# Softmax sums over four key tiles instead of eight, two heads per GpSimd add, in a kernel of attention and depthwise convolution on eight cores

## The chip, the cores and the metric

The kernel runs on all eight cores of one Trainium2 chip. Each core takes two of the sixteen images, and the cores do not talk to each other. The metric is device time in microseconds of the slowest core. TensorE (PE) does matrix products, VectorE (DVE), ScalarE (ACT) and GpSimd (POOL) work on tiles of 128 partitions, and SyncE (SP) issues DMAs. All five run their own instruction queues in order and meet through semaphores.

## The reference

An image is 384 channels of 32x32 pixels, that is 1024 tokens. Layer 0 is attention with 12 heads of 32 over all tokens, layer 1 a depthwise 11x11 convolution; both take a group-normalised input and add to it.

```python
    x = x + _L0_conv_ref(_gn(x), L0_conv_qkv_w, L0_conv_proj_w, L0_conv_proj_b)
    x = x + _L1_conv_ref(_gn(x), L1_conv_weight_coord, L1_conv_radius, L1_conv_weights)
...
        qkv = jnp.einsum('bnc,oc->bno', xt, qkv_w)
        attn = jnp.einsum('bhnd,bhmd->bhnm', q, k) * SCALE
        attn = jax.nn.softmax(attn, axis=-1)
        out = jnp.einsum('bhnm,bhmd->bhnd', attn, v)
        out = jnp.einsum('bnc,oc->bno', out, proj_w) + proj_b
...
        out = lax.conv_general_dilated(x, kernels[:, None, :, :], window_strides=(1, 1), padding=[(pad, pad), (pad, pad)], dimension_numbers=('NCHW', 'OIHW', 'NCHW'), feature_group_count=PLANES)
```

## The kernel before

Heads go in groups of four (`HG`), three groups to an image, six groups in all on a core. For one group and one half of the queries (512 of them, a **half**, numbered x = 0 to 11) the keys come in eight tiles of 128. One key tile of one half is a **step** u, 0 to 95, and the steps make up the middle of the run, from about 77 us to 571 us. The work of step u is

- `scores(u, j)`: for each head j one matmul into `score_t` (two PSUM banks, taken in turn), then ScalarE's exponential into `probs[:, u % 3, j]`, a ring of three steps;
- `add(u)`: the exponentials of eight steps (`DEN_OF`) are added up element by element in `probsum`, of which there is one (`SUM_RING = 1`). The first of eight makes no add, the second adds two tiles of `probs`, the others add one to `probsum`. GpSimd adds three of the four heads and VectorE one; from step 88 it is two and two. Each add is 128x512;
- `pv(u - 2)`: four products with V, each 32 columns wide, into `acc_o`;
- `den(w)`: when eight tiles are summed, four matmuls of `probsum` with ones give the softmax denominators in `acc_d`. It stands in step 8w+9 (`DEN_LAG = 2`), at the end of the step.

Three waits tie these together. The first add of a new group of steps waits for `den_done` of the group before, as there is one `probsum`. An exponential of step u waits for the adds of step u - 3 of its head (`wait_summed`), as it writes over that tile of `probs`. And `den` waits for the last adds of its group.

After the last `den` of half x the denominators are copied to `rden` by ScalarE (`copy_den`), turned over by DMA, inverted by VectorE (`invert`), sent back by DMA (`den_back`) and multiplied into the result by GpSimd (`divide`, L1011). There is one `rden`, so `copy_den(x + 1)` waits for `divide(x)`. The place of the divide is `divided(x)`: step 8(x+1) + `DEN_LAG` + 3, and 4 more for odd x, where DMAs of the next group are in the way.

Beside the steps, `schedule()` spreads side jobs by hand at fractions of a step: the maxima of the scores of the next group (`smax`, a matmul L728 into one of three PSUM banks and a VectorE reduction `halfmax` L1146), its queries and keys (`qk`, L716), the second image's normalisation and values (L700), the first image's projection (L855), and from step 82 the first 20 chunks of the convolution (`weigh`, `turn`, `conv`). `weigh(c)` stands some 1.4 steps ahead of the `turn(c)` on TensorE that needs it. One order, `ORDER`, is written for all engines, and each runs its own part of it in that order.

```python
    def divided(x):
        return KT * (x + 1) + DEN_LAG + RECIP_STEPS + (PACK_STEPS if x % QC == QC - 1 and x < HALVES - 1 else 0)
...
        end = KT * (x + 1) + DEN_LAG
        place(end - 0.5, ("copy_den", x))
...
        for piece, until in zip((head[0], head[1], product, head[2], head[3], den + add), UNTIL):
```

## Time and profile before

| | us |
|---|---|
| time before, median of 2 runs | 664.16 (657.25 and 671.07) |
| the profiled execution | 656.66 |
| span of its slowest core, core 1 | 654.8 |
| spans of the eight cores | 647.5 to 654.8 |
| busy in the span: TensorE / VectorE / ScalarE / GpSimd | 585.2 / 523.2 / 290.6 / 432.0 |

The span runs from the first to the last instruction of core 1; 1.9 us lie around it. Everything the change touches lies in the steps, from 77 us to 574 us of the span. A matmul's busy time counts its latency, so that matmuls in a row overlap and a busy TensorE need not be at its peak.

### The profile page before, as it was taken

What the parts mean: (1) busy time and instruction counts of PE and PEld (TensorE: products, weight loads), DVE (VectorE), ACT (ScalarE), POOL (GpSimd) and SP (SyncE); (2) the same over time, 40 slices, a digit from 0 to 9 for tenths busy, and PEclk for the clock granted to TensorE, in tenths of its full rate; (3) what the DMA queues carried; (4) which work ended last, traced back from release to release, by engine and by line L of the source; (5) the groups of instructions that cost most, each with busy time, mean ns of one, the idle gap of its engine ahead of it and who ended that gap; (6) DMA issues with size and microseconds to landing.
All of it is one profiled execution on the core that took longest, in us unless ns stands there. A gap on an engine that the chain in (4) does not pass through costs nothing.

```text
span 654.8 us, 8913 instructions; the slowest of 8 cores (647.5 to 654.8 us)
## 1 busy us (share of the span) xinstructions
PE 585.2 (89%) x2932; PEld 360.6 (55%) x2932; DVE 523.2 (80%) x841; ACT 290.6 (44%) x526; POOL 432.0 (66%) x413
## 2 busy tenths in 40 slices
PE   0789999979899999979999888888879999998997
PEld 0577435433354435535576453333337767688997
DVE  3948999899988888696775898987968667877663
ACT  1511355556356555553455445545444555412221
POOL 4500295986949898892883954969949968806440
PEclk9979999988699999998999898997679999999999
DMA  7153470009100440008000007100000010120001
GB/s 211 40 121 73 129 162 2 12 7 205 22 17 17 96 101 14 12 19 185 2 2 17 19 1 162 32 18 16 4 1 1 7 45 17 38 92 33 24 11 65
DMA packets 19346, 33.54 MB, mean 51 GB/s; under 512 B 6820, under 2 KB 8420, under 8 KB 19300
## 3 DMA queue, kind: packets, MB, share of 16 engines
q1 hardware_dynamic: 17556, 30.62, 19.7%
q10 hardware_dynamic: 1744, 2.36, 1.1%
q8 instruction: 23, 0.38, 0.2%
q14 instruction: 23, 0.19, 0.1%
HBM read 7.78 MB, written 3.15 MB: 17 GB/s over the span
## 4 chain that ended last, share of the span: by engine, by line
PE 49%; DVE 32%; issue 10%; DMA 3%; POOL 3%; ACT 2%; SPq 0%; DVEq 0%; ACTq 0%; POOLq 0%
DVE halfmax L1146 13%; PE side L820 9%; DVE probsum L543 8%; PE score_t L751 8%; PE acc_o L766 7%; PE side L728 7%; PE side L700 4%; PE side L716 3%; PE side L855 2%; PE side L801 2%; POOL probsum L543 2%; DMA y_first<-in_x 2%; DMA rden<-kp 1%; DVE zw L586 1%; PE acc_d L820 1%
## 5 line engine op out<-in xcount | busy, mean ns | idle before, releaser
L543 POOL TENSOR_TENSOR probsum<-probsum,probs 128x512 f32<-128x512 f32 x210 | 292.9, 1425 | 11.6 <-ACT probs L921 11.6
L921 ACT ACTIVATE probs<-score_t 128x512 f32<-128x512 f32 x384 | 214.1, 598 | 190.1 <-PE score_t L751 185.4
L1146 DVE TENSOR_REDUCE halfmax<-side 128x1 f32<-128x512 f32 x384 | 244.3, 677 | 41.7 <-PE side L728 41.1
L728 PE MATMUL side<-kp,qp 96*128 96x512 f32 x384 | 161.7, 445 | 30.9 <-DVE halfmax L1146 27.1
L751 PE MATMUL score_t<-qp,kp 97*128 97x512 f32 x384 | 157.9, 451 | 3.6 <-ACT probs L921 3.6
L751 PEld LDWEIGHTS score_t<-qp,kp 97*128 97x128 f32 x384 | 75.3, 200 | 109.4 <-ACT probs L921 66.9
L728 PEld LDWEIGHTS side<-kp,qp 96*128 96x128 f32 x384 | 75.8, 198 | 85.3 <-DVE halfmax L1146 63.0
L766 PE MATMUL acc_o<-probs,v 128*32 128x512 f32 x768 | 111.0, 653 | 0.0
L543 POOL TENSOR_TENSOR probsum<-probs 128x512 f32<-128x512 f32 x35 | 48.8, 1420 | 79.8 <-ACT probs L921 45.7
L543 DVE TENSOR_TENSOR probsum<-probsum,probs 128x512 f32<-128x512 f32 x78 | 99.1, 1277 | 0.6 <-ACT probs L921 0.6
L820 PE MATMUL side<-tent_hi,stage 128*128 128x352 f32 (+6 forms) x171 | 53.8, 314 | 0.0
L820 PE MATMUL side<-tent_hi,z_lo 128*128 128x352 f32 (+6 forms) x171 | 52.2, 306 | 0.0
L820 PE MATMUL side<-tent_lo,stage 128*128 128x352 f32 (+6 forms) x171 | 51.9, 305 | 0.0
L1011 POOL TENSOR_TENSOR attn<-attn,rden 128x512 f32<-128x512 f32 x12 | 15.8, 1318 | 49.9 <-DMA rden<-kp 44.0
L1198 DVE TENSOR_TENSOR z_lo<-side,stage 128x512 fp32r<-128x512 f32 x30 | 20.6, 685 | 25.3 <-ACT stage L950 25.3
L766 PEld LDWEIGHTS acc_o<-probs,v 128*32 128x32 f32 x768 | 15.6, 110 | 33.0 <-issue 23.7
L820 PEld LDWEIGHTS side<-tent_hi,z_lo 128*128 128x128 f32 x171 | 32.3, 189 | 0.5
L820 PEld LDWEIGHTS side<-tent_hi,stage 128*128 128x128 f32 x171 | 32.3, 189 | 0.3 <-DVE z_lo L1198 0.2
L820 PEld LDWEIGHTS side<-tent_lo,stage 128*128 128x128 f32 x171 | 32.3, 189 | 0.0
L586 DVE TENSOR_SCALAR zw<-y_first,wscale,wshift 128x128 f32<-128x128 f32 x48 | 29.8, 661 | 0.0
L716 PE MATMUL side<-xn_hi,w_hi 128*128 128x512 f32 x63 | 26.3, 417 | 3.8 <-ACT xn_hi L887 3.0
L950 ACT CAST stage<-score_t 128x512 fp32r<-128x512 f32 x18 | 10.6, 587 | 40.8 <-PE score_t L801 40.8
(159 smaller groups left out, 692.4 us busy)
## 6 DMA issues: line engine op xcount, KB each, us to landing
qp<-stage SPq DMA_DIRECT2D x72, 128.0 KB, 2.4
kp<-zw SPq DMA_DIRECT2D x72, 128.0 KB, 2.4
rden<-kp SPq DMA_DIRECT2D x11, 256.0 KB
attn<-in_x SPq DMA_DIRECT2D x4, 512.0 KB, 5.3
y_first<-in_x SPq DMA_DIRECT2D x3, 512.0 KB, 8.2
out_y<-y_first SPq DMA_DIRECT2D x3, 512.0 KB, 4.9
v<-in_x SPq DMA_DIRECT2D x3, 512.0 KB, 4.7
out_y<-v SPq DMA_DIRECT2D x3, 512.0 KB, 2.6
```

The source lines that it names most:

```text
L543: e.tensor_tensor(total, before, probs[:, u % PROB_RING, j, :], ALU.add).then_inc(done, 1)
L586: e.tensor_scalar(zw[:, c % ZW_RING, :, p, :], rows, wscale[:, ct, p:p + 1], wshift[:, ct, p:p + 1], ALU.mult, ALU.add).then_inc(done, 1)
L700: mm = pe.matmul(ps[:, 0:C], xn[:, ct, t * P:(t + 1) * P], w[:, ct, 2 * C:3 * C], start=(ct == 0 and part == 0), stop=(ct == CT - 1 and pa ...
L716: mm = pe.matmul(ps[:], w[:, ct, col:col + P], xn[:, ct, q:q + QN], start=(ct == 0 and part == 0), stop=(ct == CT - 1 and part == 2))
L728: pe.matmul(ps[:], qp[0:3 * D, s, t // MT, j, t % MT * P:(t % MT + 1) * P], kp[0:3 * D, s, j, keys * QN:(keys + 1) * QN], start=True, stop ...
L751: pe.matmul(score_t[k % 2][:], kp[0:3 * D + 1, s, j, t * P:(t + 1) * P], qp[0:3 * D + 1, s, qc, j, :], start=True, stop=True).then_inc(st_ ...
L766: mm = pe.matmul(acc_o[D * j:D * j + D, :], v[:, t, h * D:(h + 1) * D], probs[:, u % PROB_RING, j, :], start=(t == 0), stop=(t == KT - 1), ...
L820: mm = pe.matmul(side[bank][:, (lo - top) * IMG:(end - top) * IMG], zp[:, c % Z_RING, r, :], tp[:, dy:dy + end - lo, :], start=(first and ...
L921: act.activation(probs[:, u % PROB_RING, j, :], score_t[k % 2][:], ACT.Exp, scale=SCALE).then_inc(exp_done, 1)
L1011: pool.tensor_tensor(part, part, rden[:], ALU.mult).then_inc(attn_ready, 1)
L1146: dve.tensor_reduce(halfmax[:, half, col, keys:keys + 1], side[BANK["smax", a, k]][:], AX.X, ALU.max).then_inc(smax_read, 1)
L1198: dve.tensor_tensor(z_lo[:, c % Z_RING], side[BANK["turn", b, c]][:].rearrange("q (y c) -> q y c", c=P), z_hi[:, c % Z_RING].bitcast(F32), ...
```

## The change

Four key tiles are summed in place of eight. A group of four steps has adds in three of them, so 72 of the 96 steps add, where 84 did. GpSimd adds two heads in one instruction of 128x1024, two instructions a step, and has all four heads; VectorE adds two single heads in the last half alone (steps 88 to 95), with GpSimd's one instruction for the other two. There are 24 `den` of four matmuls where there were 12, and each stands right behind the product with V of its step, in the middle of step 4w+6, instead of at a step's end. `DEN_LAG` is 3, which also puts `copy_den` and `divide` a step later.

```diff
-DEN_OF = 8
-DEN_LAG = 2
+DEN_OF = 4
+DEN_LAG = 3
...
         product = [("pv", done)] if 0 <= done < LAST else []
-        if product and done % KT == KT - 1:
+        if summed > 0 and summed % DEN_OF == DEN_OF - 1 or u == LAST + PV_LAG - 1:
+            product.append(("den", min(summed, LAST - 1) // DEN_OF))
+        if 0 <= done and done % KT == KT - 1:
             product.append(("copy_acc", done // KT))
-        den = [("den", min(summed, LAST - 1) // DEN_OF)] if (
-            summed > 0 and summed % DEN_OF == DEN_OF - 1 or u == LAST + PV_LAG - 1) else []
...
-        for piece, until in zip((head[0], head[1], product, head[2], head[3], den + add), UNTIL):
+        for piece, until in zip((head[0], head[1], product, head[2], head[3], add), UNTIL):
...
-def pool_heads(u):
-
-    return HG - 1 if u < DVE_ADDS_FROM else HG // 2
-
-
-DVE_ADDS_FROM = LAST - STEPS + DEN_OF
...
+def pool_parts(u):
+
+    return ((0, 2), (2, 4)) if u < DVE_ADDS_FROM else ((0, 2),)
+
+
+def dve_parts(u):
+
+    return () if u < DVE_ADDS_FROM else ((2, 3), (3, 4))
+
+
+DVE_ADDS_FROM = LAST - KT
...
-        def add_up(e, u, j, done):
-
-            total = probsum[:, u // DEN_OF % SUM_RING, j, :]
-            e.wait_ge(exp_done, u * HG + j + 1)
+        def add_up(e, u, first, end, done):
+
+            total = probsum[:, u // DEN_OF % SUM_RING, first:end, :]
+            e.wait_ge(exp_done, u * HG + end)
...
-            e.tensor_tensor(total, before, probs[:, u % PROB_RING, j, :], ALU.add).then_inc(done, 1)
+            e.tensor_tensor(total, before, probs[:, u % PROB_RING, first:end, :], ALU.add).then_inc(done, 1)
```

How this moves instructions is seen at three places.

On GpSimd, before, around steps 18 to 29: the adds of eight steps, the divide of half 1 (`attn`), then the first adds of the next eight (those that read `probs` alone and wait for `den_done`), and further on the divide of half 2.

```order
L543 TENSOR_TENSOR probsum<-probs 128x512 [waits den_done,exp_done] x3
L543 TENSOR_TENSOR probsum<-probsum,probs 128x512 [waits pool_summed,exp_done] x18
L1011 TENSOR_TENSOR attn<-attn,rden 128x512 [waits acc_copied,den_back]
L543 TENSOR_TENSOR probsum<-probs 128x512 [waits den_done,exp_done] x3
L543 TENSOR_TENSOR probsum<-probsum,probs 128x512 [waits pool_summed,exp_done] x9
L1011 TENSOR_TENSOR attn<-attn,rden 128x512 [waits acc_copied,den_back]
```

The same queue now, steps 21 to 30 (`L549` and `L1017` are the same lines, moved down by six):

```order
L549 TENSOR_TENSOR probsum<-probs 128x1024 [waits den_done,exp_done] x2
L549 TENSOR_TENSOR probsum<-probsum,probs 128x1024 [waits pool_summed,exp_done] x4
L549 TENSOR_TENSOR probsum<-probs 128x1024 [waits den_done,exp_done] x2
L1017 TENSOR_TENSOR attn<-attn,rden 128x512 [waits acc_copied,den_back]
L549 TENSOR_TENSOR probsum<-probsum,probs 128x1024 [waits pool_summed,exp_done] x4
L549 TENSOR_TENSOR probsum<-probs 128x1024 [waits den_done,exp_done] x2
L1017 TENSOR_TENSOR attn<-attn,rden 128x512 [waits acc_copied,den_back]
```

The divide of half 1 stood ahead of the adds that wait for `den_done`, and now stands behind them.

On TensorE, before, the end of step 24 and step 25, with `den(2)` (`acc_d`):

```order
L766 MATMUL acc_o<-probs,v 32x512 [waits exp_done]
L766 MATMUL acc_o<-probs,v 32x512 x3
L751 MATMUL score_t<-qp,kp 128x512 [waits exp_done]
L728 MATMUL side<-kp,qp 128x512 [waits smax_read]
L751 MATMUL score_t<-qp,kp 128x512 [waits exp_done]
L728 MATMUL side<-kp,qp 128x512 [waits smax_read]
L782 MATMUL acc_d<-probsum,ones_s 32x512 [waits den_copied,dve_summed,pool_summed]
L782 MATMUL acc_d<-probsum,ones_s 32x512 x3
L728 MATMUL side<-kp,qp 128x512 [waits smax_read]
```

TensorE now, step 26, with `den(5)`:

```order
L757 MATMUL score_t<-qp,kp 128x512 [waits exp_done] x2
L734 MATMUL side<-kp,qp 128x512 [waits smax_read]
L772 MATMUL acc_o<-probs,v 32x512 [waits exp_done]
L772 MATMUL acc_o<-probs,v 32x512 x3
L788 MATMUL acc_d<-probsum,ones_s 32x512 [waits den_copied,pool_summed]
L788 MATMUL acc_d<-probsum,ones_s 32x512 x3
L757 MATMUL score_t<-qp,kp 128x512 [waits exp_done]
```

The ones matmuls stood among products 128 wide and now follow the narrow products with V.

On ScalarE, before, around the copy of half 2's denominators (`rden`):

```order
L933 COPY attn<-acc_o 128x512 [waits xn_lo_ready,pv_done]
L921 ACTIVATE probs<-score_t 128x512 [waits pool_summed,st_full]
L921 ACTIVATE probs<-score_t 128x512 [waits dve_summed,st_full]
L940 COPY rden<-acc_d 128x512 [waits attn_ready,den_done]
L921 ACTIVATE probs<-score_t 128x512 [waits pool_summed,pv_done,st_full]
```

The same copy now:

```order
L939 COPY attn<-acc_o 128x512 [waits xn_lo_ready,pv_done]
L927 ACTIVATE probs<-score_t 128x512 [waits pool_summed,st_full] x2
L927 ACTIVATE probs<-score_t 128x512 [waits pool_summed,pv_done,st_full]
L927 ACTIVATE probs<-score_t 128x512 [waits pool_summed,st_full] x3
L946 COPY rden<-acc_d 128x512 [waits attn_ready,den_done]
L911 CAST zw<-side 128x512 [waits qk_full]
L927 ACTIVATE probs<-score_t 128x512 [waits pool_summed,pv_done,st_full]
```

The copy comes one step later. In both it waits for `attn_ready`, the divide of half 1, and the exponentials of the next step are queued behind it.

## Rows read from the trace of the kernel before

**Rows 1.** The page: engine totals, then granted clock in 40 slices

```profile
PE 585.2 (89%) x2932; PEld 360.6 (55%) x2932; DVE 523.2 (80%) x841; ACT 290.6 (44%) x526; POOL 432.0 (66%) x413
...
PEclk9979999988699999998999898997679999999999
```

**Rows 2.** Stretches of one half: busy us (count) of PE, PEld, DVE, ACT, POOL, then clock

```profile
80.75:116.85 36.10, 33.90 (x162) 16.40 (x161) 33.15 (x60) 18.91 (x36) 27.12 (x21) 1.00 0.35 81
116.85:156.82 39.97, 35.88 (x158) 17.17 (x157) 39.34 (x56) 22.03 (x42) 31.29 (x23) 0.91 0.25 53
...
196.73:230.92 34.19, 33.17 (x160) 16.35 (x159) 29.77 (x46) 21.20 (x39) 30.84 (x24) 1.00 0.27 60
...
406.47:440.35 33.88, 29.57 (x139) 12.52 (x138) 33.23 (x49) 17.73 (x33) 28.35 (x21) 1.00 0.19 40
440.35:487.70 47.35, 39.05 (x143) 16.03 (x142) 37.44 (x55) 21.48 (x39) 37.27 (x36) 0.75 0.04 7
487.70:534.26 46.56, 45.37 (x304) 33.64 (x303) 31.27 (x47) 24.47 (x46) 40.87 (x55) 1.00 0.07 19
```

**Rows 3.** Waits in 80 to 574 us: total us, times, longest

```profile
PEld side L728 <- DVE halfmax L1146: 57.0, 87, 2.8
...
POOL probsum L543 <- PE acc_d L782: 34.1, 6, 14.0
...
PE side L728 <- DVE halfmax L1146: 26.5, 41, 2.4
...
ACT rden L940 <- POOL attn L1011: 8.4, 3, 3.6
...
DVE probsum L543 <- PE acc_d L782: 2.2, 3, 1.5
```

**Rows 4.** The page's groups: adds and maxima (xcount, busy us, mean ns)

```profile
L543 POOL TENSOR_TENSOR probsum<-probsum,probs 128x512 f32<-128x512 f32 x210 | 292.9, 1425 | 11.6 <-ACT probs L921 11.6
...
L1146 DVE TENSOR_REDUCE halfmax<-side 128x1 f32<-128x512 f32 x384 | 244.3, 677 | 41.7 <-PE side L728 41.1
...
L543 DVE TENSOR_TENSOR probsum<-probsum,probs 128x512 f32<-128x512 f32 x78 | 99.1, 1277 | 0.6 <-ACT probs L921 0.6
...
L1011 POOL TENSOR_TENSOR attn<-attn,rden 128x512 f32<-128x512 f32 x12 | 15.8, 1318 | 49.9 <-DMA rden<-kp 44.0
```

**Rows 5.** Line L543: duration ns min/median/max of one add

```profile
L543 POOL TENSOR_TENSOR probsum<-probsum,probs x210: 1258/1283/1791, 81.3 to 569.0; 128x512 f32<-128x512 f32 x105
L543 DVE TENSOR_TENSOR probsum<-probsum,probs x78: 669/1250/1851, 84.8 to 569.6; 128x512 f32<-128x512 f32 x78
```

**Rows 6.** GpSimd, by form: its longer two-input instructions

```profile
L1019 POOL TENSOR_TENSOR w_lo<-probs,w_hi 128x1920 fp32r<-128x1920 f32 x1 | 4.3, 4337 | 0.0
...
L1025 POOL TENSOR_TENSOR wproj_lo<-probs,wproj_hi 128x1152 fp32r<-128x1152 f32 x1 | 2.6, 2634 | 0.0
```

**Rows 7.** In order of time (start, us), around `den` and a copy of denominators

```profile
263.52 0.40 PE L716 MATMUL side<-xn_hi,w_lo 128*128 128x512 f32 x1
...
263.75 0.39 PE L716 MATMUL side<-xn_lo,w_hi 128*128 128x512 f32 x1
...
263.98 0.39 PE L728 MATMUL side<-kp,qp 96*128 96x512 f32 x1
...
264.30 1.07 PE L782 MATMUL acc_d<-probsum,ones_s 128*32 128x512 f32 x8
264.75 1.27 POOL L1011 TENSOR_TENSOR attn<-attn,rden 128x512 f32<-128x512 f32 x1 [5.43 <-DMA rden<-kp]
265.30 0.19 PEld L728 LDWEIGHTS side<-kp,qp 96*128 96x128 f32 x1 [0.84 <-issue]
...
266.12 0.59 ACT L940 COPY rden<-acc_d 128x512 f32<-128x512 f32 x1 [1.94 <-POOL attn L1011]
```

**Rows 8.** In order of time, 473 to 481 us: VectorE, then TensorE

```profile
473.61 2.67 DVE L586 TENSOR_SCALAR zw<-y_first,wscale,wshift 128x128 f32<-128x128 f32 x2
...
477.62 0.50 PE L728 MATMUL side<-kp,qp 96*128 96x512 f32 x1 [1.93 <-DVE halfmax L1146]
...
480.82 1.94 PE L766 MATMUL acc_o<-probs,v 128*32 128x512 f32 x8
```

**Rows 9.** By form: VectorE's weighing of chunks beside GpSimd's adds, and after them

```profile
L586 DVE TENSOR_SCALAR zw<-y_first,wscale,wshift 128x128 f32<-128x128 f32 x48 | 29.8, 661 | 0.0
...
L586 DVE TENSOR_SCALAR zw<-v,wscale,wshift 128x128 f32<-128x128 f32 x48 | 14.1, 340 | 0.0
```

More of the change, by code:

```diff
@@ L316 @@
 CONV_BEFORE = {bank: [t for t, _ in tiles if BANK[t] == bank][-1] for bank, _ in WINDOWS[0]}
-def pool_heads(u):
-    return HG - 1 if u < DVE_ADDS_FROM else HG // 2
-DVE_ADDS_FROM = LAST - STEPS + DEN_OF
-POOL_ADDS = [sum(pool_heads(t) for t in range(u) if t % DEN_OF) for u in range(LAST + 1)]
-DVE_ADDS = [sum(HG - pool_heads(t) for t in range(u) if t % DEN_OF) for u in range(LAST + 1)]
+def pool_parts(u):
[3 more added lines that the diff above has]
+DVE_ADDS_FROM = LAST - KT
+POOL_ADDS = [sum(len(pool_parts(t)) for t in range(u) if t % DEN_OF) for u in range(LAST + 1)]
+DVE_ADDS = [sum(len(dve_parts(t)) for t in range(u) if t % DEN_OF) for u in range(LAST + 1)]
 ATTN_PARTS = [job[1:] for job in ORDER if job[0] == "attn_hi"]
@@ L523, in wait_summed @@
             u += u % DEN_OF == 0
-            heads = pool_heads(u)
-            if j < heads:
-                e.wait_ge(pool_summed, POOL_ADDS[u] + j + 1)
-            else:
-                e.wait_ge(dve_summed, DVE_ADDS[u] + j - heads + 1)
-        def add_up(e, u, j, done):
-            total = probsum[:, u // DEN_OF % SUM_RING, j, :]
-            e.wait_ge(exp_done, u * HG + j + 1)
+            for i, (first, end) in enumerate(pool_parts(u)):
+                if first <= j < end:
+                    e.wait_ge(pool_summed, POOL_ADDS[u] + i + 1)
+            for i, (first, end) in enumerate(dve_parts(u)):
+                if first <= j < end:
+                    e.wait_ge(dve_summed, DVE_ADDS[u] + i + 1)
+        def add_up(e, u, first, end, done):
+            total = probsum[:, u // DEN_OF % SUM_RING, first:end, :]
+            e.wait_ge(exp_done, u * HG + end)
             if u % DEN_OF == 1:
@@ L537, in add_up @@
                     e.wait_ge(den_done, u // DEN_OF - SUM_RING + 1)
-                before = probs[:, (u - 1) % PROB_RING, j, :]
+                before = probs[:, (u - 1) % PROB_RING, first:end, :]
             else:
-                wait_summed(e, u - 1, j)
+                wait_summed(e, u - 1, first)
                 before = total
-            e.tensor_tensor(total, before, probs[:, u % PROB_RING, j, :], ALU.add).then_inc(done, 1)
+            e.tensor_tensor(total, before, probs[:, u % PROB_RING, first:end, :], ALU.add).then_inc(done, 1)
         def raw_x(b, ct):
@@ L774, in den @@
                 t, last = w % per_half, DEN_OF * w + DEN_OF - 1
-                for j in {pool_heads(last) - 1, HG - 1}:
+                for j in (1, HG - 1):
                     wait_summed(pe, last, j)
@@ L999, in add @@
             def add(u):
-                for j in range(pool_heads(u)):
-                    add_up(pool, u, j, pool_summed)
+                for first, end in pool_parts(u):
+                    add_up(pool, u, first, end, pool_summed)
             def divide(x):
@@ L1213, in add @@
             def add(u):
-                for j in range(pool_heads(u), HG):
-                    add_up(dve, u, j, dve_summed)
+                for first, end in dve_parts(u):
+                    add_up(dve, u, first, end, dve_summed)
             def split_attn(b, qc, g):
```

## Prediction

> **What bounds the kernel now.** I read the page first [rows 1]: TensorE is busy for 89% of the span and VectorE for 80%, and neither number says which of them sets the pace. So I cut the steps into twelve stretches, one for each half, from the start of one half's first product with V to the next, and set TensorE's work in each against its length. Two 128x512 matmuls in a row start 0.23 us apart, and four narrow matmuls (eight records) take 1.0 us, with 0.1 us lost on each side, 1.2 us in all [rows 7]. A half has nine such sets, 72 records. The half from 196.73 us thus holds (160 - 72) x 0.23 + 9 x 1.2 = 31.0 us of work in 34.2 us [rows 2]; the one from 406.47 us (139 - 72) x 0.23 + 10.8 = 26.2 in 33.9; the one from 440.35 us 27 in 47.4. Doing this for all twelve, with the shorter matmuls of the values and the convolution at their length, leaves a slack of about 5, 9, 10, 3, 5, 11, 0, 11, 8, 21, 4 and 3 us, 90 us of the 493.
>
> What fills the slack? VectorE was busy for 39.3 of 40.0 us in the second half and 33.2 of 33.9 in the ninth [rows 2], and TensorE waits for its maxima: 26.5 us with nothing running, in 41 places, and 57.0 us at the weight loads, in 87, part of which lies under a matmul that is still running [rows 3]. Where it waits, a product with V then takes 1.94 us for 1.07: the clock has fallen to its lower level [rows 8], and the tenth half has a granted clock of 0.75 [rows 2]. The halves with the small slack are those where VectorE has the least work or TensorE the most. So the steps are bound by TensorE, and in six or seven halves by VectorE on top of it. GpSimd waits 34.1 us for `den` and 44.0 us for the denominators' DMA [rows 3, 4], so it runs ahead.
>
> **What leaves VectorE.** 91 adds become 12, all in the last half. At a mean of 1277 ns [rows 4] about 79 x 1.25 = 99 us go. Five of the twelve slacks are 3 to 5 us or less; I take 4 us as what remains when VectorE is no longer in the way. The excess over 4 is 1 + 5 + 6 + 0 + 1 + 7 + 0 + 7 + 4 + 17 = 48 us. Not all of it can be had, since GpSimd sets a new floor (next part): in the ninth and tenth halves it stops the gain at about 1 and 6 us instead of 4 and 17. That leaves **-34 us**. Bounds: -20, if half the waits turn into waits for ScalarE's exponentials, and -48 with the clock kept up.
>
> **What GpSimd does.** 245 adds of 512 become 138 of 1024 elements. No 1024 add is in the trace. Nearest are two-input instructions of 1152 elements at 2634 ns and 1920 at 4337 [rows 6]: 2.2 ns an element and some 80 ns fixed, so 1024 takes 2.35 us; two single adds undisturbed take 2 x 1.28 = 2.57, and two at the worst 2 x 1.79 = 3.58 [rows 5]. I take 2.4 us, near the first, because the mean of 1425 ns against a median of 1283 [rows 4, 5] is time lost to VectorE's adds, which are gone. Then GpSimd's adds take 138 x 2.4 = 331 us for 342 before: two heads in one instruction save next to nothing.
>
> The new form is a loop: a group's first add waits for the `den` before, six adds follow, and `den` waits for them. One turn is 6 x 2.4 + 1.0 for `den` + some 0.3 for two hand-overs = 15.7 us, 17.0 with a divide (1.28, every other turn). Four steps at the best pace of the trace (33.9 / 8 = 4.24 us) are 17.0 us. So the loop just fits, and a half cannot go below about 33 us; 4 steps are 20.5 us on the mean. Within a turn the ring of three fits too: the exponential of head 2 one step after `den` needs an add that ends 4.9 us after `den`, about when its score is there.
>
> **More ones matmuls.** 12 sets among wide matmuls at 1.2 us become 24 behind the products with V, where the switch between wide and narrow is paid already: 24 x 1.0 - 12 x 1.2 = +9.6 us on TensorE. In halves where GpSimd is the floor some is hidden: **+9 us**, bounds +4 and +14 (if each still pays 1.2). The 0.1 us on either side of a set is what [rows 7] shows for the switch.
>
> **A wait that is added.** `copy_den(x+1)` on ScalarE waits for `divide(x)`. For odd x that divide now stands in GpSimd's queue behind the first adds of a group, and these wait for `den(2x+3)`, the very one whose result the copy is to take. From the end of that `den`: 4.9 us for two adds, 1.3 for the divide, 0.6 for the copy [rows 7], and then the first exponential of the next step, 0.6: 7.5 us. TensorE gets from `den` to the score that needs it in a step less `den`, 4.0 to 4.3 us. It stands 3.3 us, for x = 1, 3, 5, 7, 9: 16.5 us. Before, the same copy waited 8.4 us in three places, because the DMA was late [rows 3, 7]; a step more now covers that DMA. I take half of those 8.4 as TensorE's loss, and 2 us in the five for slack that the halves had anyway: **+10 us**, bounds 0 (the copy late, nothing behind it late) and +25 (each stall also drops the clock for a product with V and its neighbours).
>
> **The convolution beside the last steps.** From step 82 `weigh(c)` is queued on GpSimd behind adds of 4.8 us a step, once in four steps behind a wait for `den` as well; three adds took 3.8 before. It is needed 1.4 steps later. By my count chunks 5 to 11 come 0.5 to 0.7 step late, once: **+3.5 us**. In steps 89 and 93 VectorE's adds wait for a `den` half a step away, with turned chunks behind them: within the same term's bounds, 0 to +8.
>
> **Longer GpSimd instructions beside VectorE.** A VectorE add takes 669 ns at best and 1851 at most, and the difference, 1.18 us, is nearly one GpSimd add; a weighing of 128 elements has a mean of 661 ns beside the adds and 340 after them [rows 5, 9]. So VectorE waits for the GpSimd instruction in progress to end, and that now lasts 2.4 us. VectorE keeps 24 such instructions of 512 elements and 48 weighings in the steps, which wait 0.2 to 0.5 us each: doubled, some 24 us more against the 99 that go. Four chunks are weighed while maxima still run, where [rows 8] shows the cost: two weighings of 2.67 us, a wait of 1.93, a lower clock. **+3 us**, bounds 0 and +10. The maxima, read from PSUM, stay at 677 ns beside all this [rows 4]. The Trainium skill (SBUF — State Buffer, Who interferes with whom) states that GpSimd and VectorE take a shared pair of ports under an exclusive lock for a whole instruction, and that `tensor_reduce` never contends on this chip. The trace agrees, with 1.18 us and 677 ns; by the rule alone the worst wait is a whole new instruction, which the third rival prices.
>
> **Sum.** 654.8 - 34 + 9 + 10 + 3.5 + 3 = 646.3 us of span, and 1.9 around it: **648 us** for the profiled execution of 656.66. Of the two timed runs of before, the one of 657.25 agrees with it; the median of 664.16 is pulled up by the other. I forecast against 657. A measurement here tells 2% (13 us) from no change, so 643.5 and 670 are the marks.
>
> **Rivals.**
>
> *VectorE was the larger brake.* The whole excess of 48 us goes and the clock stays up, since most of its drops follow waits for VectorE; the copies cost 5 us, the chunks and the lock nothing: 654.8 - 48 + 9 + 5 + 1.9 = 623 at the most, about 632 with a part of the loop's floor. For it: VectorE at 98% in two halves. Against: the ninth half, with a clock of 1.00, ran at 4.24 us a step already, and GpSimd's loop stops it there.
>
> *GpSimd's loop becomes the pace.* If a 1024 add takes T, the 24 turns take 24 x (6T + 1.3 + 0.64) us, and the stalls behind the copies grow by 2 x (T - 2.4) each. With TensorE's mean after the change, (493 - 34 + 9) / 24 = 19.5 us, the loop decides from T = 2.9 us. At T = 3.1 the turns take 493 and the stalls 23 us: 654.8 - 493 + 493 + 23 = 678, with what surrounds them 680 us, slower by 3.5%. For it: the worst single adds give 3.58, and one `probsum` leaves no way to run ahead. Against: [rows 6].
>
> *It doesn't bring the relief.* The waits for maxima turn into waits for exponentials, as scores have two banks only and TensorE already waits there: -20 in place of -34, so 662 us. The lock rule alone, with every wait doubled on the path, would give +10 for +3 and so 655.
>
> **How the numbers follow.** The forecast's own case, 640 to 655 us, has 0.5. The larger brake has 0.25, at 632. No relief or a costlier lock has 0.15, at 655 to 665, and the loop as the pace 0.1, at 680. Faster than 643.5: 0.25 and a fifth of the forecast's case, 0.35. Slower than 670: 0.1 and a little of the third, 0.12. The rest, 0.53, is within 2%. The range of 8 in 10 is 628 to 666.
>
> **What the profile after would show.** The 1024 adds at a median near 2.35 us, 132 + 6 of them, with waits for `acc_d` in most turns and hardly one for the denominators' DMA. TensorE's waits for maxima at 57.0 us falling under 20. Ones matmuls in sets of eight records directly behind `acc_o`, 1.0 us each. ScalarE's copy to `rden` waiting for GpSimd's divide five times, 3 to 4 us each, and the next exponentials late behind it. VectorE some 80 us less busy. I am wrong if the adds take 2.9 us or more, if the waits for maxima stay, or if TensorE waits for `probsum` at `den`.

## The result: 6.4% slower, and the profile after

The changed kernel takes 700.11 us (median of 11 runs, 696.04 to 714.47); the kernel before takes 657.75 us beside it (10 runs). The ratio is **1.064**, with a 95% interval of 1.060 to 1.068, or 42 us on a kernel of 654. The forecast was 648 us and its upper end 666. Disturbed runs, in which cores were granted a lower clock than usual and took longer, are left out of every ratio. A time of 700 us lies beyond every case that was given a chance: the highest was the loop as the pace, at 680.

The page of the changed kernel, slowest core, the lines that answer [rows 1]:

```profile
span 694.2 us, 8747 instructions; the slowest of 8 cores (685.2 to 694.2 us)
...
PE 594.1 (86%) x3028; PEld 368.1 (53%) x3028; DVE 480.2 (69%) x762; ACT 290.1 (42%) x526; POOL 418.8 (60%) x306
...
PEclk9989999977989999979999898996759999999999
```

TensorE is busy 8.9 us longer, as forecast, and the span is 39.4 us longer, so some 30 us are new standing. Twelve of the 39 fall into the tenth half, which took 59.5 us for 47.4 [rows 2], at a granted clock of 0.72 for 0.75 (us; PE, PEld, DVE, ACT, POOL busy; clock):

```profile
458.10:517.60 59.50, 37.38 (x151) 16.30 (x150) 40.39 (x49) 20.39 (x37) 36.03 (x27) 0.72 0.04 8
```

VectorE is 43 us less busy, where 80 were forecast; most of what is missing is in the rows below. The waits in 80 to 610 us answer [rows 3] (us, times, longest):

```profile
ACT probs L927 <- PE score_t L757: 199.9, 141, 9.1
POOL probsum L549 <- PE acc_d L788: 155.2, 23, 16.0
DVE halfmax L1152 <- PE side L734: 84.7, 89, 3.7
...
PEld side L734 <- DVE halfmax L1152: 57.6, 36, 8.8
...
PE side L734 <- DVE halfmax L1152: 44.4, 25, 8.4
...
ACT rden L946 <- POOL attn L1017: 19.6, 5, 4.6
ACT probs L927 <- POOL probsum L549: 17.7, 18, 1.7
PE score_t L757 <- ACT probs L927: 15.6, 9, 4.0
```

Three things have changed, and one has not. TensorE's weight loads wait for maxima as long as before (57.6 us for 57.0), where the prediction had said under 20 and had named this as a sign of being wrong. TensorE itself stands longer for maxima (44.4 us for 26.5), in fewer places (25 for 41), with a longest of 8.4 us for 2.4. ScalarE's copy of the denominators waits for the divide five times, 19.6 us for 8.4 in three. And GpSimd stands still for the ones sets for 155.2 us, where it was 34.1. The page's groups for GpSimd's adds, for [rows 4], and the durations of VectorE's attention remainders, line L1229 (L1223 before):

```profile
L549 POOL TENSOR_TENSOR probsum<-probs 128x1024 f32<-128x1024 f32 x46 | 110.1, 2413 | 201.3 <-PE acc_d L788 155.2
L549 POOL TENSOR_TENSOR probsum<-probsum,probs 128x1024 f32<-128x1024 f32 x92 | 219.0, 2408 | 0.0
```

```profile
L1229 DVE TENSOR_TENSOR w_lo<-attn,z_lo x6: 622/675/9299, 297.1 to 387.4; 128x512 fp32r<-128x512 f32 x6
L1229 DVE TENSOR_TENSOR xn_lo<-attn,xn_hi x6: 674/1458/7581, 405.8 to 618.0; 128x512 fp32r<-128x512 f32 x6
```

The wide add costs the 2.4 us that were forecast. But one subtraction of 0.68 us took 9.30. In order of time, VectorE and then GpSimd at that place:

```profile
294.75 1.29 DVE L1152 TENSOR_REDUCE halfmax<-side 128x1 f32<-128x512 f32 x2 [0.49 <-PE side L734]
297.08 9.30 DVE L1229 TENSOR_TENSOR w_lo<-attn,z_lo 128x512 fp32r<-128x512 f32 x1 [1.05 <-ACT z_lo L974]
306.30 0.68 DVE L1152 TENSOR_REDUCE halfmax<-side 128x1 f32<-128x512 f32 x1
...
295.32 1.26 POOL L1017 TENSOR_TENSOR attn<-attn,rden 128x512 f32<-128x512 f32 x1
296.55 9.28 POOL L549 TENSOR_TENSOR probsum<-probsum,probs 128x1024 f32<-128x1024 f32 x4
...
307.03 0.80 PE L734 MATMUL side<-kp,qp 96*128 96x512 f32 x1 [7.81 <-DVE halfmax L1152]
```

The subtraction, issued in the first of four adds, ends 0.55 us after the fourth. It waited not for the instruction in progress alone, which is the most that [rows 5] show, but for three more behind it. The maxima stood behind it, and TensorE for 7.81 us behind them. Six instructions of VectorE between SBUF tiles took far longer than one wide add would explain (9.3, 7.6, 5.5, 4.8, 4.8 and 3.9 us). They make some 32 us in which VectorE counts as busy and waits.

The other stall, at the end of an odd half (GpSimd, ScalarE, TensorE in order of time):

```profile
195.52 4.71 POOL L549 TENSOR_TENSOR probsum<-probs 128x1024 f32<-128x1024 f32 x2 [3.76 <-PE acc_d L788]
...
200.18 1.26 POOL L1017 TENSOR_TENSOR attn<-attn,rden 128x512 f32<-128x512 f32 x1
201.40 4.67 POOL L549 TENSOR_TENSOR probsum<-probsum,probs 128x1024 f32<-128x1024 f32 x2
201.53 0.59 ACT L946 COPY rden<-acc_d 128x512 f32<-128x512 f32 x1 [4.63 <-POOL attn L1017]
...
203.16 0.79 PE L757 MATMUL score_t<-qp,kp 97*128 97x512 f32 x1 [4.05 <-ACT probs L927]
```

This is the queue of the prediction: `den`, two adds, the divide, the copy, the exponential, the score. It adds one cast between the copy and the exponential, and TensorE stands 4.05 us where 3.3 were worked out.

### The profile page after: what moved, and what is told of

The parts are those of the page before. It is cut to its first block, busy times and chain, and to the rows that moved or that the text cites. A ratio compares the mean times of both kernels' runs of the same rounds, so it can differ in the third digit from the quotient of the medians.

```text
span 694.2 us, 8747 instructions; the slowest of 8 cores (685.2 to 694.2 us)
## 1 busy us (share of the span) xinstructions
PE 594.1 (86%) x3028; PEld 368.1 (53%) x3028; DVE 480.2 (69%) x762; ACT 290.1 (42%) x526; POOL 418.8 (60%) x306
## 4 chain that ended last, share of the span: by engine, by line
PE 60%; DVE 21%; issue 10%; POOL 5%; ACT 2%; DMA 1%; SPq 0%; ACTq 0%; POOLq 0%; DVEq 0%
PE score_t L757 11%; PE acc_o L772 11%; PE side L734 9%; PE side L826 8%; DVE halfmax L1152 6%; PE side L722 4%; PE side L706 4%; PE acc_d L788 3%; POOL probsum L549 3%; DVE xn_lo L1229 2%; PE side L807 2%; DVE zw L592 2%; PE side L861 2%; DVE xn_lo L1129 1%; DMA y_first<-in_x 1%
## 5 line engine op out<-in xcount | busy, mean ns | idle before, releaser
L549 POOL TENSOR_TENSOR probsum<-probs 128x1024 f32<-128x1024 f32 x46 | 110.1, 2413 | 201.3 <-PE acc_d L788 155.2
L549 POOL TENSOR_TENSOR probsum<-probsum,probs 128x1024 f32<-128x1024 f32 x92 | 219.0, 2408 | 0.0
L734 PE MATMUL side<-kp,qp 96*128 96x512 f32 x384 | 154.0, 434 | 46.9 <-DVE halfmax L1152 44.9
L757 PE MATMUL score_t<-qp,kp 97*128 97x512 f32 x384 | 165.1, 462 | 16.3 <-ACT probs L927 16.1
L592 DVE TENSOR_SCALAR zw<-y_first,wscale,wshift 128x128 f32<-128x128 f32 x48 | 34.6, 761 | 0.0
L772 PEld LDWEIGHTS acc_o<-probs,v 128*32 128x32 f32 x768 | 15.7, 112 | 35.0 <-issue 20.3
L788 PE MATMUL acc_d<-probsum,ones_s 128*32 128x512 f32 x192 | 26.7, 629 | 1.0 <-POOL probsum L549 1.0
L722 PE MATMUL side<-xn_lo,w_hi 128*128 128x512 f32 x63 | 26.2, 417 | 0.0
```

Source lines behind the costliest of these rows:

```text
L549: e.tensor_tensor(total, before, probs[:, u % PROB_RING, first:end, :], ALU.add).then_inc(done, 1)
L592: e.tensor_scalar(zw[:, c % ZW_RING, :, p, :], rows, wscale[:, ct, p:p + 1], wshift[:, ct, p:p + 1], ALU.mult, ALU.add).then_inc(done, 1)
L722: mm = pe.matmul(ps[:], w[:, ct, col:col + P], xn[:, ct, q:q + QN], start=(ct == 0 and part == 0), stop=(ct == CT - 1 and part == 2))
L734: pe.matmul(ps[:], qp[0:3 * D, s, t // MT, j, t % MT * P:(t % MT + 1) * P], kp[0:3 * D, s, j, keys * QN:(keys + 1) * QN], start=True, stop ...
L757: pe.matmul(score_t[k % 2][:], kp[0:3 * D + 1, s, j, t * P:(t + 1) * P], qp[0:3 * D + 1, s, qc, j, :], start=True, stop=True).then_inc(st_ ...
L772: mm = pe.matmul(acc_o[D * j:D * j + D, :], v[:, t, h * D:(h + 1) * D], probs[:, u % PROB_RING, j, :], start=(t == 0), stop=(t == KT - 1), ...
```

## The experiments

Thirteen variants of the kernel and two kernels for the port alone. They ran on other chips than the comparison above, where before took 653.6 to 654.0 us (662.4 on the last); ratios are to before on the same chip. A difference of two ratios is uncertain by 2 to 4 us.

**1. Is it the width of an add?**

```diff
-    return ((0, 2), (2, 4)) if u < DVE_ADDS_FROM else ((0, 2),)
+    return ((0, 1), (1, 2), (2, 3), (3, 4)) if u < DVE_ADDS_FROM else ((0, 1), (1, 2))
```

> The changed kernel with GpSimd's adds one head wide again (four of 128x512 a step in place of two of 128x1024); four key tiles a sum, the late divides and the ones matmuls behind the products stay. Theory A (a VectorE instruction with its operands in SBUF that meets a run of 1024-wide GpSimd adds waits for several of them, not for one): with 512-wide adds no VectorE instruction should take over 2.0 us where four took 4.8 to 9.3 us, TensorE's waits for maxima fall from 44 us idle to under 25, and the time falls by 20 to 35 us, to 665 to 680. Rival B (the late divides and the turn of the sum are what costs): the copy of the denominators still waits some 4 us five times, and the time stays within 8 us of 700.

Measured: 699.26 us, ratio 1.068 (1.064 to 1.072). Theory A is refuted, and Rival B's time came: adds of half the width lose as much, and VectorE's long waits are as long, now past seven adds more than the one in progress:

```profile
295.31 10.35 DVE L1229 TENSOR_TENSOR w_lo<-attn,z_lo 128x512 fp32r<-128x512 f32 x1 [0.86 <-ACT z_lo L974]
```

In the changed kernel the width is neither the harm nor a gain.

**2. What are the late divides worth?** `divided(x)` is 8(x+1) + `DEN_LAG` + 3 + `PACK_STEPS` for odd x: it was 9 steps behind the half and is 10 in the change, since `DEN_LAG` went from 2 to 3. This puts it back to 9, ahead of the adds that wait for `den`; its inversion and its DMAs move with it.

```diff
-PACK_STEPS = 4
+PACK_STEPS = 3
```

> The changed kernel with the divides of odd halves (and the inversion, its DMAs and the split behind it) one step earlier, so that they stand ahead of the first adds of a group in GpSimd's queue. Rival B: the five waits of the denominators' copy for the divide, 19.6 us in all, fall under 6 us and the time by 15 to 25 us, to 675 to 685. Theory A alone: the copy's waits go as well, but the long VectorE instructions stay where GpSimd has adds in a row, and the time falls by no more than 8 us beyond what the copies give back; if the long ones sat only behind a late divide, which makes GpSimd's adds queue up, they go too and the time falls by 30 or more.

Measured: 676.94 us, ratio 1.035 (1.032 to 1.038), as Rival B expected. ScalarE's wait for the divide is gone from the list of waits. One step of place is worth 2.9%, **19 us by the ratios** (22 against run 1 on the same chip). TensorE's stands for exponentials fell from 15.6 to 2.8 us and those for maxima from 44.4 to 37.8, which is 19 us together. The long VectorE waits remain, with 9.3 and 9.1 us. The waits, 80 to 590 us:

```profile
POOL probsum L549 <- PE acc_d L788: 119.4, 22, 15.3
...
PEld side L734 <- DVE halfmax L1152: 49.6, 32, 9.6
...
PE side L734 <- DVE halfmax L1152: 37.8, 19, 9.2
...
PE score_t L757 <- ACT probs L927: 2.8, 5, 0.8
```

**3. The wide add in the kernel before.** Sums over eight tiles, sets at the end of the step, VectorE keeps its head; only heads 0 and 1 share an add.

```diff
+    return ((0, 2), (2, 3)) if u < DVE_ADDS_FROM else ((0, 2),)
```

> The kernel before with one thing changed: GpSimd adds heads 0 and 1 in one instruction of 128x1024 and head 2 in one of 128x512 (from step 88 one of 1024), VectorE keeps head 3. Eight key tiles a sum, den and divide as before. Theory A: VectorE's 78 adds, which waited for one GpSimd add at most (1851 ns), now wait for a mean of 2 us or more and some over 4 us, and the kernel is slower than 657 by 20 us or more. Rival (width only sets the longest single wait, 2.4 us): the mean of VectorE's adds goes from 1277 to about 1600 ns, 25 us more of VectorE in 91 adds, and the kernel takes 660 to 672.

Measured: 678.03 us (668.68 to 687.68) against 653.96. Without the disturbed ones 668.68 and 676.70 are left, too far apart for a ratio: some 15 to 23 us slower. TensorE stood 37.7 us for maxima, in 34 places, at the longest 5.2 us (26.5, 41 and 2.4 before), and one of VectorE's own adds took 6.46 us, past three GpSimd instructions more than the one in progress. The mean of VectorE's 78 adds was 1304 ns for 1277, so both expectations missed: the mean hardly rose, but a few waits are long. Beside VectorE's adds the width does harm; in run 1, where VectorE has hardly any, it did none.

**4. The port by itself.** GpSimd adds in a row; VectorE's add of 128x512 is released after two of them (after one of the widest).

> Not the attention: a small kernel whose GpSimd runs adds in a row (operands in SBUF) while one VectorE add of 128x512, all its own tiles in SBUF, is released when two of them are done (after the first of three for the widest). Four rounds of eight cases: 12 adds of 512 with no wait between them, with a wait on the add two back, and four back; 8 of 768; 6 of 1024 with no wait, two back, one back; 3 of 2048. The output is the input copied. Theory A: with 512-wide adds VectorE's add takes under 2.0 us, with 1024 and no wait or a wait two back it takes 5 us or more, up to the end of the run. Rival (the lock goes over at the end of the instruction in progress): under 2.0 us at 512, under 3.1 us at 1024, under 5.3 us at 2048.

Measured, VectorE's adds of one round, beside GpSimd adds of 512 (three times), 768, 1024 (three times) and 2048 elements:

```profile
16.43 1.66 DVE L86 TENSOR_TENSOR result<-mine,other 128x512 f32<-128x512 f32 x1 [14.49 <-POOL total L74]
31.61 1.73 DVE L86 TENSOR_TENSOR result<-mine,other 128x512 f32<-128x512 f32 x1 [13.52 <-POOL total L74]
46.86 1.73 DVE L86 TENSOR_TENSOR result<-mine,other 128x512 f32<-128x512 f32 x1 [13.52 <-POOL total L74]
63.19 2.27 DVE L86 TENSOR_TENSOR result<-mine,other 128x512 f32<-128x512 f32 x1 [14.60 <-POOL total L74]
78.96 2.81 DVE L86 TENSOR_TENSOR result<-mine,other 128x512 f32<-128x512 f32 x1 [13.49 <-POOL total L74]
93.36 2.81 DVE L86 TENSOR_TENSOR result<-mine,other 128x512 f32<-128x512 f32 x1 [11.60 <-POOL total L74]
107.89 0.69 DVE L86 TENSOR_TENSOR result<-mine,other 128x512 f32<-128x512 f32 x1 [11.72 <-POOL total L74]
122.70 4.96 DVE L86 TENSOR_TENSOR result<-mine,other 128x512 f32<-128x512 f32 x1 [14.11 <-POOL total L74]
```

Each waits for one GpSimd instruction and no more, as the rival has it; where GpSimd has to wait for its own last add (the seventh), VectorE doesn't wait at all. The Trainium skill (SBUF — State Buffer, Who interferes with whom) states an exclusive lock for a whole instruction. These rows agree, with 0.98 us on top of 0.68 for an add of 512 and 4.28 for 2048. The 9.30 us in the kernel are more than that, past three instructions that started after VectorE's; there the measurement decides.

**5. Does the length of GpSimd's run decide?** The same kernel for the port, with longer runs and other moments of release.

> No attention here: VectorE's add of 128x512 by itself (0.68 us when nothing runs beside it) against runs of GpSimd adds of 128x512 (20 in a row) or 128x1024 (12 in a row), each waiting for the add two before it as in the kernel. What varies is how many GpSimd adds of the run are done when VectorE's add is released. In the changed kernel nearly all of VectorE's instructions that were passed over by several GpSimd adds came when GpSimd had been running for over 6 us (6.4 to 11.4) and VectorE had done nothing between SBUF tiles in that time; of some 160 that came sooner four were. Theory A: that time is what decides. Then 512 wide released after 2 or 4 adds (2.6, 5.2 us) takes 1.7 us and after 6 or 9 adds over 5 us; 1024 wide released after 1 or 2 takes 2.8 us, after 3, 4 or 6 (7.2 us and more) over 5 us; released after 6 with a VectorE add of one element after 4 it takes 2.8 us again, with that one after 2 it is long. With a one-element GpSimd add behind each wide one it may get in there. Theory B: the waits past several adds come from something else in the kernel (what ScalarE or the transfers do at that time, the semaphores waited for); then every form here stays at 1.7 and 2.8 us.

Measured: all 48 of VectorE's long adds took 1.66 to 2.95 us, so Theory A is refuted. Released 14 us into an unbroken run of 1024 adds it still got in at the next boundary:

```profile
L94 DVE TENSOR_TENSOR result<-mine,other x48: 1656/2810/2953, 17.6 to 1307.8; 128x512 f32<-128x512 f32 x48
```

**6. The new denominators alone.** Sums over four, sets behind the products, heads split as before, sets two steps behind.

```diff
-DEN_LAG = 3
+DEN_LAG = 2
...
+    return ((0, 1), (1, 2), (2, 3)) if u < DVE_ADDS_FROM else ((0, 1), (1, 2))
...
+    return ((3, 4),) if u < DVE_ADDS_FROM else ((2, 3), (3, 4))
```

> The kernel before with the new denominators alone: sums over four key tiles, their ones matmuls behind the products with V, 24 sets in place of 12; the heads stay split as before, GpSimd three and VectorE one, each add of 128x512. (The sets come two steps behind the sum's last tile, not three, since VectorE's own add would otherwise stand ahead of a set that it waits for.) GpSimd has 9 adds in four steps in place of 21 in eight. Theory A (the fourth head and the wide add are what costs, beyond the late divides): the ones matmuls cost 6 to 9 us, GpSimd's smaller load gives some back: 650 to 662 us, no VectorE instruction over 3 us. Theory B (the sum over four tiles is itself the harm, because GpSimd stands still until a set is done, up to 16 us, and then works through a long run in which VectorE is passed over and divides come late): 670 us and more, with VectorE instructions over 4 us and ScalarE waiting for a divide at its copies about five times.

Measured: 663.57 us, ratio 1.016 (1.012 to 1.019), **10 us**, and no VectorE instruction over 2 us on line L1229: 1853 ns at most, and 1871 on any of the eight cores. Nearly Theory A, whose range ended at 662: the sum over four costs these 10 us and none of the long waits.

**7 and 8. An earlier divide where the divide isn't late.** `PACK_STEPS` 3 in the kernel of run 6, and in the kernel before.

```diff
-PACK_STEPS = 4
+PACK_STEPS = 3
```

> The same kernel (sums over four tiles, heads split as before) with the divide of the odd halves placed three steps behind instead of four, as in the run that took 23 us off the changed kernel. If the late divides are what the sum over four tiles costs, this is 10 us or more under the run without it, and no copy waits for a divide. If the smaller GpSimd load already brings the divides in time, the two are within 4 us.

> The kernel before, with only the divide of the odd halves one step earlier. ScalarE waited three times for such a divide, 8.4 us in all. If these waits stand on the path, 646 to 650 us against 654; if GpSimd's adds behind the earlier divide, or its wait for the inverted denominators, take it back, within 2 us of before.

Measured: 666.11 us, ratio 1.019 (1.015 to 1.022), and 658.00, ratio 1.006 (1.004 to 1.008). Neither gains; before loses 0.6%, which neither case expected. ScalarE's waits for the divide, 8.4 us [rows 3], are gone from before too, but TensorE's stands for maxima rose from 26.5 to 32.0 us and GpSimd's for the sets from 34.1 to 58.7. So moving the divide won nothing; what the 8.4 us cost by themselves stays open. The 19 us belong to the step that carried the divide behind two waiting adds.

**9. The sets two steps behind.** One line of the changed kernel; all four heads stay on GpSimd, wide. By `divided(x)` it puts the divide of odd halves back to 9 steps too, as in run 2; unlike run 2, it also puts the divides of even halves and all copies of denominators a step earlier.

```diff
-DEN_LAG = 3
+DEN_LAG = 2
```

> The changed kernel with each ones set two steps behind its sum's last tile, not three. GpSimd, which may not begin the next sum before the set has read the last, stood 155 us for the sets; it begins a step earlier, and its divides come earlier too. Theory A (GpSimd's stand and the long run of adds behind it make the divides late and pass VectorE over): 675 to 688 us, copy waits for a divide under 10 us. Theory B (a set two steps behind finds GpSimd's last add not done, and now TensorE waits): PE or its weight loads wait for probsum by 10 us and more, no gain, 695 to 710 us.

Measured: 663.97 us, ratio **1.014** (1.010 to 1.019). 33 of the 42 us are gone, more than either theory allowed. The waits in 80 to 574 us:

```profile
POOL probsum L549 <- PE acc_d L788: 49.1, 12, 6.6
...
PEld side L734 <- DVE halfmax L1152: 33.9, 39, 2.7
...
PE side L734 <- DVE halfmax L1152: 22.3, 22, 2.0
...
PEld acc_d L788 <- POOL probsum L549: 6.2, 4, 3.0
```

On this core, the slowest, TensorE's longest stand for a maximum is 2.0 us again, but not on all: on four others a remainder of L1229 took 8.2 to 8.5 us, and TensorE stood 7.0 to 7.3 us for a maximum. So the passing over became rarer and did not go. GpSimd stands 49.1 us in place of 155.2. The price, weight loads that wait for the sum, is 6.2 us in four places. Against run 2, whose odd divides stand in the same step, the lag with what moves along is worth 2.1%: **14 us**.

**10. Both.** `DEN_LAG` 2 and `PACK_STEPS` 3.

> Both: the sets two steps behind and the divide of the odd halves three steps behind. Against the run with VectorE's head kept (666.1 us, the same lag and the same divide) this one differs only in the last head going to GpSimd and in the adds being 1024 wide. If GpSimd's stand for the sets was all that made the fourth head dear, 664 to 668 us; if the fourth head itself makes it so, 673 to 680 us.

Measured: 663.03 us, ratio 1.015 (1.010 to 1.020), within a microsecond of run 9. Against run 7 (666.1 us, one head on VectorE) it is no slower: with the shorter lag, GpSimd's fourth head costs nothing. One remainder took 8.14 us here, and TensorE stood 32.1 us for maxima where run 9 has 22.3, at the same time: the sum of such stands does not give the price by itself.

**11. VectorE's remainders moved to GpSimd,** in the kernel of run 2.

```diff
+            def attn_rest(b, qc, g):
+                pool.wait_ge(attn_hi_ready, ATTN_PARTS.index((b, qc, g)) + 1)
...
+                pool.tensor_tensor(attn_part(b, qc, g, True), attn_half(qc, g), attn_part(b, qc, g, False).bitcast(F32),
```

> The changed kernel with the divide of the odd halves three steps behind (676.9 us), and with the twelve attention remainders per core (attn minus its rounded part, 128x512, between SBUF tiles) on GpSimd in place of VectorE. These were VectorE's longest instructions (9.3, 9.1 and 5.5 us, each past up to four GpSimd adds). Theory A: the waits of VectorE past several adds are part of the loss; with them away PE waits less for maxima (38.0 us before) and the run comes to 664 to 670 us, although GpSimd works 15 us more. Theory B: they cost nothing, because TensorE had other work or because GpSimd's own lateness sets the time; then 677 us or more.

Measured: 669.64 us, ratio 1.023 (1.020 to 1.027), 1.2% or 8 us less than run 2, although GpSimd has 12 instructions more. TensorE's stands for maxima fell from 37.8 to 18.9 us. This fits Theory A: VectorE's being passed over did cost time. VectorE also has twelve instructions less, some 8 us of work; that this gave the gain is unlikely, as 66 adds less gained 1 us from run 6 to run 9, but it isn't excluded. How much of the 14 us of the lag it is was not tried.

**12. The place of the sets alone,** in the kernel before.

```diff
         product = [("pv", done)] if 0 <= done < LAST else []
+        if summed > 0 and summed % DEN_OF == DEN_OF - 1 or u == LAST + PV_LAG - 1:
+            product.append(("den", min(summed, LAST - 1) // DEN_OF))
...
-        for piece, until in zip((head[0], head[1], product, head[2], head[3], den + add), UNTIL):
+        for piece, until in zip((head[0], head[1], product, head[2], head[3], add), UNTIL):
```

> The kernel before with its 12 ones sets behind the products with V, in place of the end of the step; sums over eight tiles, heads split as before. The kernel with the denominators of four alone was 10 us slower than before. Theory A: that is the price of 12 more sets (96 more ones matmuls, estimated at 9 us); then moving alone is within 3 us of 653.7. Theory B: half or more of it comes from the new place, where TensorE or the weight load waits for a sum not ready; then 658 us or more here, with waits of PE for probsum.

Measured: 659.95 us, ratio 1.008 (1.005 to 1.011), 5 us. By this, of the 10 us of run 6 half is the place, and half twelve more sets with all that comes with them. That is Theory B, but not by its reason: TensorE and its weight loads waited 2.2 us for `probsum`.

**13 to 15. What stays, and where the relief is.** The first edit is in the kernel before, the second in the kernels of runs 9 and 6.

```diff
-    return HG - 1 if u < DVE_ADDS_FROM else HG // 2
+    return ((0, 2), (2, 4)) if u < DVE_ADDS_FROM else ((0, 2),)
```

```diff
-        for piece, until in zip((head[0], head[1], product, head[2], head[3], add), UNTIL):
+        for piece, until in zip((head[0], head[1], product, head[2], head[3], den + add), UNTIL):
```

> The kernel before (sums over eight tiles, sets at the end of the step, two steps behind), with VectorE's head given to GpSimd as well, two heads to an add of 1024: GpSimd has 14 adds of 2.35 us in eight steps, some 33 us in a stretch of about 40, and VectorE's adds go but for the last half. It is the predicted relief of VectorE alone. Theory A (the relief is worth what was forecast, and only the lag took it back): 620 to 640 us. Theory B (TensorE is busy 585 to 592 us whatever VectorE does, and a maximum that comes sooner only moves the wait to another line): 650 to 665 us, with GpSimd's divides late at the copies.

> The changed kernel with the sets two steps behind (664.0 us), and at the end of the step as in the kernel before. In the kernel before the move behind the products cost 6 us. Theory A: the place costs as much here, 656 to 660 us. Theory B: here the earlier place lets GpSimd begin its next sum sooner, which is worth more than it costs; then 664 to 672 us.

> The kernel before with sums over four tiles alone: 24 sets at the end of the step, two steps behind, heads split as before. Theory A: twelve more sets cost about 4 us, the rest of the 10 was their place; 656 to 660 us. Theory B: 12 more sets cost the 9 us estimated from their matmuls, 661 to 664 us. Theory C: GpSimd's and VectorE's seventh fewer adds pay for them, 650 to 655 us.

Measured: 678.30 us, ratio 1.034 (1.025 to 1.042), for the fourth head in before; 663.57, ratio 1.014 (1.001 to 1.026), for the kernel of run 9 with its sets at the end; 671.13, ratio 1.019 (1.005 to 1.033), for the kernel of run 6 with its sets at the end. The last two can't be told from runs 9 and 6, with intervals of 8 and 9 us on either side: the place that cost 5 us in before is not seen to cost anything here. In the last, with adds of 512 and the heads split, one of VectorE's adds took 7.98 us on one core. The first is clear, and beyond both theories. VectorE's relief in the kernel before, with GpSimd's adds taking 33 us a half, is a loss of 22 us, and again TensorE's waits for maxima are few and long, with a remainder of 10.97 us:

```profile
PEld side L734 <- DVE halfmax L1152: 52.9, 39, 10.0
...
PE side L734 <- DVE halfmax L1152: 34.4, 12, 9.7
```

**The account,** from the ratios, in us of a kernel of 654:

| step | compared | us |
|---|---|---|
| sets behind the products | 12 to before | +5 |
| sums over four, 24 sets | 6 to 12 | +5 |
| the fourth head on GpSimd, adds of 1024 | 9 to 6 | -1 |
| sets three steps behind, not two, with copies and even divides | 2 to 9 | +14 |
| and the odd divides a step later | changed to 2 | +19 |
| sum | changed to before | +42 |

Each kernel is compared with the next, so the rows add up to the whole by construction. Another order would share them out otherwise: with sums over eight the fourth head costs 22 us. No variant was faster than before.

## Why the prediction was wrong

**The step that failed is "What leaves VectorE", -34 us.** Run 9 has run 6's denominators and lag and 66 of VectorE's adds less, and is as fast: the term is worth -1 us, give or take 4. (The adds are wide too; by run 1 that costs nothing where VectorE has hardly any.) The step from "VectorE has less to do" to "TensorE stands less" is what failed. TensorE's waits for maxima in run 6, to be set beside those of run 9:

```profile
PEld side L734 <- DVE halfmax L1152: 50.3, 81, 2.3
...
PE side L734 <- DVE halfmax L1152: 24.0, 37, 1.8
```

The weight loads wait 16 us less in run 9 (33.9). TensorE itself stands 22.3 us for 24.0, and over the eight cores 20 to 26 us for 21 to 24. In its span TensorE was idle for 68.8 us in run 6 and 70.9 in run 9. Two stretches of run 6 and the same two of run 9, the first half and the eighth (us; PE, PEld, DVE, ACT, POOL busy; clock), show what became of it:

```profile
80.40:117.70 37.30, 34.59 (x173) 16.87 (x172) 33.07 (x58) 19.30 (x36) 22.27 (x18) 1.00 0.33 78
363.50:408.50 45.00, 41.61 (x200) 22.52 (x199) 37.17 (x65) 22.15 (x41) 25.40 (x19) 0.96 0.19 43
```

```profile
79.40:113.30 33.90, 33.27 (x169) 17.01 (x168) 25.58 (x52) 19.23 (x36) 26.68 (x13) 1.00 0.37 86
355.30:407.20 51.90, 44.44 (x197) 24.52 (x196) 39.22 (x59) 22.06 (x41) 27.23 (x13) 0.87 0.17 37
```

In the first half the relief is there: 37.3 us becomes 33.9. In the eighth 6.9 us are lost again. VectorE has its six adds less and is busy 2 us more, because one remainder took 5.92 us, waiting for three GpSimd adds; the granted clock fell from 0.96 to 0.87. The prediction took the slack of a half for time that VectorE would set free. Over the whole run VectorE's adds take 80 us less (94.4 to 14.3), but VectorE is only 36 us less busy (498.3 to 462.7): its other instructions between SBUF tiles wait longer beside the wide adds, the 48 weighings of chunks alone 32.9 us for 20.6. And VectorE's waits for TensorE's maxima matmuls rose from 51.7 us to 85.3: it is idler, and TensorE not faster. Of the rivals, "It doesn't bring the relief" came nearest, with 0.15, but stopped at 662 us, and not by its mechanism: weight loads of scores waited 60.0 us for exponentials in run 9 and 57.6 in run 6. What fills TensorE's slack in place of the maxima is not shown beyond these rows. (Six of the twelve slacks are 5 us or less, not five; the sum does not change by it.)

**"A wait that is added", +10 us, was mis-sized: 19.** Place and count (five) are as forecast, the length nearly (19.6 us in all, 4.6 at the longest, for 3 to 4), and the working gave 16.5. It was then cut by 4.2, half of what the same copies had waited before, and by 2 for slack. Run 8 took the old waits away and won nothing, so no run supports the offset. The bound of +25 held.

**The longer lag was never costed as a term.** The change has each set a step later, and the prediction read this as cover for the denominators' DMA. With one `probsum`, GpSimd cannot begin a sum until the set before has read it; a step later for the set is a step of standing in each of 24 turns. The loop was priced at 15.7 us a turn from `den` to `den`, with the time from the last add to its `den` left out as two hand-overs of 0.3 us. GpSimd stood 155.2 us there, in 23 places, up to 16.0. The lag, with the copies and even divides that move with it, cost +14 us. What follows such a stand is a run of four to six adds without a gap, and in such runs VectorE was passed over. That the 14 us come by this way is argued; run 11 supports it for a part.

**"Longer GpSimd instructions beside VectorE", +3 us, had the wrong worst case.** The sum let a VectorE instruction wait for one GpSimd instruction, 2.4 us at most, which is what runs 4 and 5 show of the port alone. In the kernel the worst were 9.30 and 7.58 us. What these waits cost is within the 14 and 19 us above and wasn't separated. The row that speaks against the limit was in the trace of before, on a core that the prediction didn't read; slowest-core rows [rows 5] end at 1851 ns, and core 5 has

```profile
L543 DVE TENSOR_TENSOR probsum<-probsum,probs x78: 669/1255/5514, 84.4 to 568.7; 128x512 f32<-128x512 f32 x78
```

**Right:** the ones matmuls. They run in sets behind `acc_o`, and 9 us was forecast for what measures 10, though by run 12 half of the 10 comes from the place alone, and the prediction had counted the place as a saving of 0.2 us a set; so far the number is luck. Right too the 1024 add at 2.4 us, so that the rival of a loop as the pace did not come to pass by its own condition (2.9 us an add). Nor is that rival's 680 us to be credited: GpSimd was 60% busy, and stood because it was told to wait. The term of the convolution, +3.5 us, was not tried by itself.

**What stays open** is why VectorE is passed over by several GpSimd instructions in some places and not in others. It isn't the width (run 1), nor the length of GpSimd's run (run 5), nor a property of the port with a VectorE and a GpSimd add alone (runs 4 and 5). Nor does it need the longer lag (run 9's other cores), or VectorE's adds to be gone (7.98 us in run 15, 5.51 in before). In the changed kernel it follows long runs that start after a stand; the wait of 9.3 us is in the same instruction on all eight cores, that of 7.6 on three. What ScalarE, TensorE or the transfers do at those moments wasn't varied, nor the tiles and the type that VectorE writes.

## What to carry to other kernels

A lag in steps is also the time for which a single buffer is held: before moving a reader of it one step later, count how long the writer then stands, and what it does in one burst afterwards. Where two engines keep each other waiting, as VectorE and GpSimd do in run 4, work moved from the one to the other frees the first only if the second has gaps at the right places; look for the longest single wait, on all cores, and not at the sum of busy time. And when a place in a queue is computed from a constant, changing the constant moves everything that is computed from it: here the divides, for 19 of the 42 us.

## What the hardware showed unexpectedly

- A VectorE instruction between SBUF tiles can be passed over by several GpSimd adds in a row. One of 0.68 us took 9.30 us, to the end of the add in progress and three more (1024 elements), and 10.35 us, to the end of the one in progress and seven more (512 elements). With two engines alone it waited for one GpSimd instruction only: 1.7 us beside adds of 512, 2.3 beside 768, 2.8 beside 1024 and 5.0 beside 2048.
- Four GpSimd adds of 128x1024 back to back take 9.28 us, and eight of 512 take 9.84. Two heads in one instruction save some 6% of GpSimd's time, and no time of the kernel.
- `tensor_reduce` from PSUM stayed at 0.68 us beside all of it, 681 ns on the mean in the changed kernel for 677 before.
